# Norms by ScalarE square roots, cosine sums on GpSimd, and full-row products in a two-layer attention and FFN kernel

### What does this kernel compute?

```python
def _L0_xattn_ref(visual_features, text_features, Wv, bv, Wt, bt):     # cosines of projected tokens
    v = einsum('bsd,hd->bsh', visual_features, Wv) + bv
    t = einsum('bsd,hd->bsh', text_features, Wt) + bt
    dots = einsum('bih,bjh->bij', v, t)
    denom = maximum(norm(v)[:, :, None] * norm(t)[:, None, :], 1e-8)
    return dots / denom

x = x + _L0_xattn_ref(_layernorm(x), ctx_768, ...)      # x: 8 x 128 x 128
x = x + _L0_ffn_ref(_layernorm(x), ...)                 # integers of x by one maximum over ALL tokens; 4-bit weights by blocks of 32
x = x + _L1_xattn_ref(_layernorm(x), ctx_768, ...)      # 8 heads, softmax over the 1024 rows of the context
x = x + _L1_ffn_ref(_layernorm(x), ...)                 # 8 experts, top 2
```

### What was edited?

The norms are taken by ScalarE (`Sqrt`, out of PSUM) and inverted by VectorE, and so are the standard deviations of the second layer norm; GpSimd's powers for them are gone. GpSimd adds the cosines to `xs`, with one weight scaling between its two sums. The text rows are transposes instead of products; dot products of the two halves go to separate banks, and the first half no longer waits for the second. The order of work on ScalarE, VectorE and TensorE changes around these. ScalarE's second standard deviations are computed among its casts, the table of Sqrt is loaded first and that of Sigmoid later. The one-row products of the second attention become products over 97 rows with a stationary operand that is zero but for its last row. Three runs of fill products are longer.

```diff
-        WARM = {"first loads": 15, "second layer norm": (4, 4), "token integers": 7, "up scale": 24,
-                "quantisation": {2: 13, 3: 22, 4: 4}, "attention layer norm": 8,
+        WARM = {"first loads": 18, "second layer norm": (4, 4), "token integers": 7, "up scale": 24,
+                "quantisation": {2: 13, 3: 22, 4: 6}, "attention layer norm": 9,
...
+        def norms_of(k):
+            sums = ps[:, NSQ_BANKS[k], :].rearrange("p (g j h c) -> p g h j c", g=2, j=2, h=2)[:, :, :, :, 0]
+            return sums if k == 0 else sums[:, k - 1, :, :]
...  GpSimd
             rstd_pow(0)
             rstd_pow(1)
-            norm_pow(0)
-            norm_pow(1)
-            norm_pow(2)
...
-            pool.wait_ge(cos_added, 1)
+            def add_cosines(h):
+                pool.wait_ge(cos_ready, h + 1)
+                g.tensor_tensor(out=half(xs, h), in0=half(xs, h), in1=half(cosr, h), op=ALU.add).then_inc(cos_added, 1)
+            add_cosines(0)
             back_to_scale(0)
+            add_cosines(1)
             back_to_scale(1)
-            rstd_pow(2)
-            pool.wait_ge(cos_added, 2)
             back_to_scale(2)
-            rstd_pow(3)
...  TensorE
-                    i = mm(ps[:, 6 + g, j * P:(j + 1) * P], rn[:, 0, g * HB + j:g * HB + j + 1].to_broadcast([P, P]), ident[:, :],
-                           start=True, stop=True)
+                    i = tr(ps[:, 6 + g, j * P:(j + 1) * P], rn[:, 0, g * HB + j:g * HB + j + 1].to_broadcast([P, P]), ident[:, :])
...
-                        i = mm(ps[:, h, c], vT[rows_of(h), c], tT[rows_of(h), c], start=True, stop=True)
+                        i = mm(ps[:, 2 * g + h, c], vT[rows_of(h), c], tT[rows_of(h), c], start=True, stop=True)
...
-            squared_norms(vsq, range(0, 2), 2)
+            squared_norms(vsq, range(0, 2), 1)
+            text_rows(0)
             visual(1)
-            text_rows(0)
+            pe.wait_ge(t_ready, 1)
+            pe.wait_ge(norm_ready, 1)
+            dot_products(0)
             pe.wait_ge(vsq_ready, 2)
-            squared_norms(vsq, range(2, 4), 3)
-            pe.wait_ge(t_ready, 1)
-            pe.wait_ge(nsq_ready, 1)
-            dot_products(0)
+            squared_norms(vsq, range(2, 4), 2)
+            text_rows(1)
+            pe.wait_ge(norm_ready, 2)
             dot_products(1)
-            text_rows(1)
...
+            pe.wait_ge(cos_ready, 2)          # between the query and the value products of watt
...
-                    mm(o, ctxT_hi[C:CW, k], qT_hi[C:CW, cols(u)], start=False, stop=True).then_inc(st_ps, 1)
+                    mm(o, last_row[:, :], qT_hi[:, cols(u)], start=False, stop=True).then_inc(st_ps, 1)
...  ScalarE
-            nc.scalar.preload_act_table(ACT.Sigmoid)
+            nc.scalar.preload_act_table(ACT.Sqrt)
...
+            def norms(k):
+                act.wait_ge(nsq_ps, k + 1)
+                ...
+                af(out, norms_of(k), ACT.Sqrt, bias=nsq_min[:, 0:1]).then_inc(norm_ready, 1)
+            def deviations(g):
+                act.wait_ge(var_ready, 3 + g)
+                af(std[:, g * HB:(g + 1) * HB], mv[:, g * HB:(g + 1) * HB, 1], ACT.Sqrt).then_inc(std_ready, 1)
...
+            take_tokens(0)
+            af(tT[:, :], ps[:, 0, :], ACT.Identity, bias=s0("bt", P)).then_inc(t_ready, 1)
+            norms(0)
+            square_visual(0)
+            take_tokens(1)
+            norms(1)
+            norm_products(0, 2)
+            square_visual(1)
+            norm_products(2, HB)
+            weights_back(0)
+            norms(2)
+            weights_back(1)
+            norm_products(HB, NB)
             weights_back(2)
...          ctxT_hi, deviations(0), both casts of A, deviations(1), take_values(0)
             (then the two normalised blocks, take_weights(0), take_values(1), take_weights(1), take_weights(2))
...
                 af(xqT_hi[:, cols(h)], xnT[:, cols(h)], ACT.Identity, bias=minus_magic[:, 0:1]).then_inc(xqT_hi_ready, 1)
+            nc.scalar.preload_act_table(ACT.Sigmoid)
...  VectorE
+            v.memset(last_row[0:C, :].bitcast(fp32), 0.0)
+            v.memset(last_row[C:CW, :].bitcast(fp32), 1.0)
...
+            def reciprocal_norms(k):
+                dve.wait_ge(norm_ready, k + 1)
+                v.reciprocal(norm_place(rn, k), norm_place(norm, k)).then_inc(rn_ready, 1)
...
-                dve.wait_ge(dots_ps, 2)
+                dve.wait_ge(dots_ps, g + 1)
...
-            def add_cosines(g):
-                dve.wait_ge(cos_ready, g + 1)
-                v.tensor_tensor(half(xs, g), half(xs, g), half(cosr, g), ALU.add).then_inc(cos_added, 1)
+            def second_stats(g):
                 dve.wait_ge(cos_added, g + 1)
                 for b in range(g * HB, (g + 1) * HB):
                     i = token_stats(b)
                 link(i)
                 norm_stats(g * HB, (g + 1) * HB)
             cosines(0)
-            add_cosines(0)
+            reciprocal_norms(2)
+            weight_integers(2)
             cosines(1)
-            add_cosines(1)
+            second_stats(0)
+            second_stats(1)
...
-            dve.wait_ge(rstd_ready, 3)
-            for b in range(HB):
+            reciprocal_deviations(0)
+            for b in range(2):
+                normalise(b)
+            reciprocal_deviations(1)
+            v.scalar_tensor_tensor(out=nmr[:, NB - 2:NB], in0=mv[:, NB - 2:NB, 0], scalar=-1.0, in1=rstd[:, NB - 2:NB],
+                                   op0=ALU.mult, op1=ALU.mult).then_inc(nmr_ready, 1)
+            for b in range(2, HB):
                 i = normalise(b)
             i.then_inc(xn2_ready, 1)
-            dve.wait_ge(rstd_ready, 4)
-            v.scalar_tensor_tensor(out=nmr[:, NB - 2:NB], ...)
```

More of the change, by code:

```diff
@@ L63, in xattn_ffn_two_layers @@
         bstat, mv = sb("bstat", [P, NB, 9]), sb("mv", [P, NB, 2])
-        rstd, nmr = sb("rstd", [P, NB]), sb("nmr", [P, NB])
+        std, rstd, nmr = sb("std", [P, NB]), sb("rstd", [P, NB]), sb("nmr", [P, NB])
         ctx, ctxT = sb("ctx", [P, NB, C]), sb("ctxT", [C, T])
@@ L69, in xattn_ffn_two_layers @@
         small0, small1 = sb("small0", [P, small0_in.shape[1]]), sb("small1", [P, small1_in.shape[1]])
-        nsq, rn = sb("nsq", [P, 2, NB]), sb("rn", [P, 2, NB])
+        norm, rn, nsq_min = sb("norm", [P, 2, NB]), sb("rn", [P, 2, NB]), sb("nsq_min", [P, 1])
         wf_s, wf_rs = sb("wf_s", [P, NWB]), sb("wf_rs", [P, NWB])
@@ L80, in xattn_ffn_two_layers @@
         x3T = sb("x3T", [P, P])
+        last_row = sb("last_row", [CW, P], fp32r)
         max_cols = sb("max_cols", [P, NH, CW], fp32r)
@@ L133, in xattn_ffn_two_layers @@
         t_ps, tsq_ready, t_ready = sem("t_ps"), sem("tsq_ready"), sem("t_ready")
-        nsq_ps, nsq_ready, rn_ready, cos_ready = sem("nsq_ps"), sem("nsq_ready"), sem("rn_ready"), sem("cos_ready")
+        nsq_ps, norm_ready, rn_ready, cos_ready = sem("nsq_ps"), sem("norm_ready"), sem("rn_ready"), sem("cos_ready")
         cos_added = sem("cos_added")
@@ L144, in xattn_ffn_two_layers @@
         xn2_ready, xq_ready, xqT_hi_ready, xqT_lo_ready = sem("xn2_ready"), sem("xq_ready"), sem("xqT_hi_ready"), sem("xqT_lo_ready")
+        std_ready = sem("std_ready")
         nmr_ready, xn2_act, x_inv_ready, xq_act = sem("nmr_ready"), sem("xn2_act"), sem("x_inv_ready"), sem("xq_act")
@@ L171, in xattn_ffn_two_layers @@
         XQ_BANKS = (6, 5)
+        NSQ_BANKS = (1, 2, 4)
         Q_PARTS = ((1, 0, HH // 2), (2, HH // 2, HH // 2), (3, HH, HH))
@@ L200, in blocks, with norm_place @@
             return t[:, w * FC0:(w + 1) * FC0, :].rearrange("p c (n k) -> p (c n) k", k=BLK)
+        def norms_of(k):
+            sums = ps[:, NSQ_BANKS[k], :].rearrange("p (g j h c) -> p g h j c", g=2, j=2, h=2)[:, :, :, :, 0]
+            return sums if k == 0 else sums[:, k - 1, :, :]
+        def norm_place(t, k):
+            return t[:, 0, :] if k == 0 else t[:, 1, (k - 1) * HB:k * HB]
         @block.sync
@@ L227, in _ @@
             g.memset(plus_magic[:, :], MAGIC)
+            g.memset(nsq_min[:, :], NSQ_MIN)
             g.memset(minus_half[:, :], -0.5).then_inc(const_step, 1)
@@ L233, in rstd_pow @@
             def rstd_pow(k):
-                b = slice(k % 2 * HB, (k % 2 + 1) * HB) if k < 4 else slice(0, 1)
-                pool.wait_ge(var_ready, k + 1)
+                b = slice(k * HB, (k + 1) * HB) if k < 2 else slice(0, 1)
+                pool.wait_ge(var_ready, k + 1 if k < 2 else k + 3)
                 g.tensor_tensor(out=rstd[:, b], in0=mv[:, b, 1], in1=minus_half[:, b], op=ALU.pow).then_inc(rstd_ready, 1)
[L239 to L243, removed]
             g.memset(base_e[:, :], E1)
@@ L278, in _ @@
                             ).then_inc(ctx_split, 1)
-            rstd_pow(4)
+            rstd_pow(2)
             pool.wait_ge(ld["small1"], 16)
@@ L289, in _ @@
                                 op=ALU.subtract).then_inc(q_lo_ready, 1)
-            rstd_pow(5)
+            rstd_pow(3)
```

(105 more changed lines are left out.)

### What did one profiled run look like?

One profiled execution on the slowest core, in us unless ns is written; L12 is line 12 of the kernel. 1 busy time (PEld: TensorE's weight loads), 2 busy tenths in 40 slices (PEclk: granted clock), 3 DMA queues, 4 the chain that ended last, 5 costly groups with the idle time before them and its releaser, 6 DMA issues.

```text
span 114.7 us, 1889 instructions; the slowest of 8 cores (111.8 to 114.7 us)
## 1 busy us (share of the span) xinstructions
PE 105.2 (92%) x688; PEld 89.9 (78%) x688; DVE 83.4 (73%) x229; ACT 64.4 (56%) x129; POOL 22.1 (19%) x36
## 2 busy tenths in 40 slices
PE   5968999897999999987799999999999898999991
PEld 5935799795888999976677567777787497999990
DVE  5698889999999998997349577938875771664241
ACT  5006569747669999960043394694454802767440
POOL 7070848700880000000344000000000001100000
PEclk9999999999999999999999967999999999999888
DMA  2999999999300000000000000000000000000000
GB/s 67 249 290 298 316 338 343 340 320 319 133 6 3 0 0 0 0 6 0 0 0 3 0 0 0 0 6 0 0 0 0 0 0 0 6 0 0 0 0 23
DMA packets 1704, 8.78 MB, mean 77 GB/s; under 512 B 192, under 2 KB 576, under 8 KB 1312
## 3 DMA queue, kind: packets, MB, share of 16 engines
q1 hardware_dynamic: 1552, 8.61, 24.0%
q10 hardware_dynamic: 144, 0.07, 0.3%
HBM read 8.61 MB, written 0.07 MB: 76 GB/s over the span
## 4 chain that ended last, share of the span: by engine, by line
PE 58%; DVE 23%; ACT 5%; DMA 5%; issue 5%; SPq 1%; POOL 0%; DVEq 0%; ACTq 0%
PE ps L577 7%; PE ps L585 7%; DMA ctxT<-ctxT_dram 5%; DVE max_cols L1035 4%; PE ps L301 4%; PE ps L516 3%; PE ps L517 3%; PE ps L518 3%; DVE act L963 3%; PE ps L507 3%; PE ps L508 3%; PE ps L509 3%; PE ps L325 2%; PE ps L431 2%; DVE bstat L781 2%
## 5 line engine op out<-in xcount | busy, mean ns | idle before, releaser
L301 PE MATMUL ps<-ones 128*128 128x128 f32 x232 | 29.8, 287 | 1.2 <-POOL minus_half L228 1.2
L301 PEld LDWEIGHTS ps<-ones 128*128 128x128 f32 x232 | 28.9, 204 | 1.4 <-POOL minus_half L228 1.2
L237 POOL TENSOR_TENSOR rstd<-mv,minus_half 128x4 f32<-128x4 f32 (+1 forms) x6 | 5.3, 880 | 57.3 <-DVE mv L786 57.2
L749 ACT ACTIVATE E<-ps 128x512 f32<-128x512 f32 x16 | 9.7, 604 | 8.9 <-PE ps L509 8.1
L1044 DVE TENSOR_TENSOR P_lo<-E,P_hi 128x512 fp32r<-128x512 f32 x16 | 11.0, 690 | 4.8 <-ACT P_hi L751 4.5
L763 ACT ACTIVATE hid<-ps,small 128x128 f32<-128x128 f32 x32 | 9.2, 368 | 5.0 <-PE ps L577 5.0
L1035 DVE TENSOR_REDUCE max_cols<-ps 128x1 fp32r<-128x1024 f32 x8 | 9.4, 1218 | 3.5 <-PE ps L473 3.4
L577 PE MATMUL ps<-x4T,w 128*128 128x128 f32 x64 | 9.0, 286 | 0.4 <-ACT x4T L759 0.4
L585 PE MATMUL ps<-w,hid 128*128 128x128 f32 x64 | 9.0, 291 | 0.0
L577 PEld LDWEIGHTS ps<-x4T,w 128*128 128x128 f32 x64 | 8.1, 200 | 0.6 <-ACT x4T L759 0.6
L585 PEld LDWEIGHTS ps<-w,hid 128*128 128x128 f32 x64 | 8.4, 207 | 0.0
(11 more groups left out here) (187 smaller groups left out, 206.8 us busy)
## 6 DMA issues: line engine op xcount, KB each, us to landing
w<-w_dram SPq DMA_DIRECT2D x2, 2048.0 KB, 22.2
watt<-watt_dram SPq DMA_DIRECT2D x1, 1792.0 KB, 13.0
wf<-wf_dram SPq DMA_DIRECT2D x1, 576.0 KB, 7.6
xs<-x_dram SPq DMA_DIRECT2D x2, 256.0 KB, 4.1
b<-b_dram SPq DMA_DIRECT2D x1, 512.0 KB, 25.3
ctxT<-ctxT_dram SPq DMA_DIRECT2D x1, 384.0 KB, 6.0
ctx<-ctx_dram SPq DMA_DIRECT2D x1, 384.0 KB, 14.1
small<-small_dram SPq DMA_DIRECT2D x1, 88.0 KB, 12.9
```

The source lines that it names most:

```text
L301: mm(ps[:, bank, 0:P], ones[:, :], ones[:, :], start=True, stop=True)
L749: i = af(E[:, t, :], o, ACT.Exp, scale=SM_SCALE)
```

### What were the times without the change?

| | |
|---|---|
| median, lowest, highest of three runs | 118.53, 115.23, 119.52 us |
| profiled execution, its own time | 116.58 us |
| its span on the slowest core (core 5) | 114.7 us |
| spans of cores 0 to 7 | 112.2, 111.8, 114.1, 113.9, 113.6, 114.7, 114.6, 112.8 us |
| mean granted TensorE clock of cores 0 to 7 | 1.000, 1.000, 0.985, 0.985, 0.986, 0.971, 0.970, 0.988 |
| PE, DVE, ACT, POOL busy, core 5 | 105.2 (92%), 83.4 (73%), 64.4 (56%), 22.1 (19%) us |

### Faster or slower?

Run time went down by 0.67%.

The changed kernel takes 115.29 us, the median of 42 runs (114.69 to 119.89), where the kernel before takes 117.86 us over 42 runs (115.23 to 123.67). The ratio of the compared runs is 0.9933 with a 95% interval of 0.9911 to 0.9954: 0.7% faster, within 2%. The ratio leaves out the disturbed runs; the medians do not, and most runs of before lie high, so that the medians are 2.57 us apart.

What follows compares the result with a forecast made beforehand. A chain over VectorE, GpSimd and TensorE was taken to bound the first attention and second layer norm, TensorE the score stage. From 116.58 us, -0.2 - 1.6 + 0.1 gave 114.9 us, range 112.9 to 118.2.

Steps and rivals of the forecast that it cites:

- First stage: First attention and second layer norm: earlier statistics, mostly given back at reciprocals and the bias term; sum -0.2 us.
- the first cosines: First stage: square roots on ScalarE, reciprocals on VectorE and one-pass text transposes bring them about 0.7 us earlier.
- the second statistics: First stage: VectorE loses both sums of xs to GpSimd, so these statistics end about 0.6 us earlier.
- reciprocals and the bias term: First stage: two reciprocals of about 0.2 us each and the bias term ahead of the first half's end give the gain back.
- transposes: TensorE transposes that opened the second layer norm at 22.63 us start at most some 0.2 us earlier.
- the load of the Sigmoid table: First stage: the new table load, 1.28 us, fits into ScalarE's idle 1.43 us.
- GpSimd's sums of 128x512: First stage: GpSimd takes both sums of xs at an estimated 1.1 us each, the second behind one weight scaling.
- Score stage: Behind the one-row products four of eight cores fall in clock; 97 rows should mostly end this, -1.6 us on slow cores.
- Longer fills: Three fill runs grow by 3, 2 and 1 products of 0.11 us, mostly in waits: +0.1 us.
- The way to the slower side: Clock fall follows idle time and stays; TensorE also falls ahead of second layer norm: 119.0 us; slower by over 2% 0.10.

### Why the prediction had the main mechanism right and its size wrong

The time of 114.9 us was forecast and 115.29 us measured. The forecast change, 1.7 us against a profiled execution of 116.58 us, was too large: the ratio of 0.9933 is 0.8 us (0.0067 of 117 us). That 114.9 and 115.29 us lie close is in part luck: the forecast was counted down from one execution with falls on four cores, while all 42 runs before have a median of 117.86 us and a lowest of 115.23 us.

**The main cause.** The products with one row ahead of the first score tiles let TensorE's clock fall on some cores, and the change makes them products over 97 rows. With this alone done to the kernel before, the median goes from 116.16 to 114.84 us and the ratio is 0.993, close to the whole change's 0.9933 on another chip and to 0.9911 for the change without its longer fills on the same chip. With this alone undone in the changed kernel the median is 116.74 us, and the clock falls to 0.54 and 0.50 on a core right behind these products. Counted over all runs of the experiments, 38 of 46 executions of the kernel before had a core with a fallen clock, and 8 of 35 executions of the three kernels with full rows (full rows alone, the change with the old fill counts, the whole change). That these products bring the falls is shown in both directions. Whether it is their few rows or the pause of some 0.18 us that comes with them is not: full rows remove both.

**First stage: -0.2 us forecast, -0.28 us measured.** Most steps held: the first cosines 0.7 us earlier (0.91 us measured, counted from the text products on core 5 before and core 1 after), the second statistics 0.6 us earlier (0.60), most of it given back at reciprocals and the bias term, transposes at most 0.2 us earlier (0.09), and the load of the Sigmoid table inside ScalarE's idle time. Given back were 0.50 us: the reciprocals, forecast at 0.2 us each, hold up the chain for 0.10 and 0.12 us, the bias term takes 0.16 us, and the first half's normalisations, now in two runs, 0.12 us more. One term was mis-sized: GpSimd's sums of 128x512 took 1.58 and 1.26 us, not the estimated 1.1, and VectorE waited 0.44 us for the second; the chain of waits now runs through GpSimd for 4% of the span. VectorE does the same sum in 0.69 us. (The Trainium skill, GPSIMD Engine Reference, Engine selection, puts two-input elementwise work on GpSimd at about half VectorE's speed; 1.26 and 1.58 against 0.69 us agree.) One gain was not seen: 0.19 us at the maximum over the tokens, because the bias term and the wait for GpSimd's power no longer stand in VectorE's way to it. Without it the stage would have gained 0.09 us, so the closeness of -0.2 us is in part luck.

**Score stage: "as many columns, and the fall should mostly go: -1.6 us on the slow cores".** That the falls go with the one-row products was right, and the size of a fall too: fallen cores reached the expert stage 1.2 to 1.5 us late, one with a longer fall 3.0 us. The step that failed is this term in the sum: it was priced at a whole fall, -1.6 us, where the falls were worth about 0.4 to 0.6 us in the compared runs. The prediction took the fall of one execution and subtracted it whole from that execution's 116.58 us, as though every run that counts had one. In some runs of before no core falls (4 of 23 on one chip, at 115.0 us on average), and the best runs had been near 115 us all along (115.23 us is the lowest of 42). A cure for something that comes in some executions lowers the median by more (2.57 us) than the compared runs (0.8 us). How the 0.8 us divide: 0.43 us are the steady gain that the stages of core 0 show, and the rest, some 0.4 us, is inferred to be falls in the compared runs of before, since for those runs only the times are kept, and the longer first fills may take some of the steady gain back. On the chip of the first experiments it can be read: the compared runs of the kernel before average 115.60 us, those of them without a fall 115.01 us, so the falls are worth 0.59 us there.

**Also not foreseen:** the full-row products start sooner. Behind a full-height fill the first one-row product started 0.32 us after the fill's start, the first 97-row product 0.14 us after it, and this reaches the end: with full rows alone, core 0 ends 104.16 us after its text products instead of 104.38 us. (The Trainium skill, TensorEngine Tiling (Array Packing), Key Properties, says that a change of tiling mode drains TensorE. The 0.18 us would fit this; no run here varied the mode by itself.)

**Longer fills: +0.1 us forecast, not settled.** Counted from the start of the text products, the cores end at 103.94 to 104.02 us with the old counts and at 103.94 to 104.09 us with the longer ones, so the two later runs of fills cost nothing that can be seen. But that count starts behind the longest addition, the three products of the first fill. On three of eight cores of the changed kernel the chain of waits runs through this first fill (6.84 us on core 5), on one of eight in the changed kernel with the old counts and on none in the kernel before. The price was also too low: a fill product is two records of 0.11 us in the trace (twelve records in 1.50 us against eight in 1.06), so each added product takes about 0.22 us, and the "0.11 us" is half of one. In whole times, runs without a fall are 0.53 us under such runs of the kernel before with the old counts and 0.27 us under them with the longer ones, on two chips and with four such runs of the kernel before on each: a cost of some tenths is possible and not shown.

**The way to the slower side** was that the fall depends on idle time and stays, and that TensorE's longer wait ahead of the second layer norm brings another. The wait did grow, to 0.60 us on core 1 of the changed kernel from 0.43 us on core 5 of the kernel before (1.0 us was feared), and no core fell there. With two fills put into the 0.26 us of idle time ahead of the one-row products, 6 of 10 executions still had a fallen core and the ratio was 0.9987 (0.9904 to 1.007): the idle time is unlikely to be the main cause, though a part in it stays open.

### What carries over to other kernels?

Where cores of one program differ, compare their stages from an event that all share (here the first product on loaded data): a gain of 0.1 us on each core then stands clear of transfers that vary by 1.8 us. What the change does ahead of that event has to be looked at by itself, as the longer first fills show. When an execution shows a fallen clock on some cores, count over many executions how often it falls before pricing a cure from one of them. Look for products that use few rows right ahead of the fall; filling the same instruction up with zero rows cost no time here (0.94 against 0.96 us for three).

### What did the runs show of the hardware?

- Three products of 512 columns with one row, 0.96 us in all, were followed by a granted clock of 0.54 and 0.50 (that is the level of 1.2 GHz against 2.4 GHz) for three to seven microseconds while TensorE is busy without a pause; with 97 rows and the same columns (0.94 us) no such fall was in any of four profiles (32 cores) between 66 and 72 us. No run parts the few rows from the pause ahead of the products. The fall came on some cores of an execution and not on others with the same timeline. (The Trainium skill, TensorE: Matmul & The Clock Gate, Part 1, says that the activity monitor's window runs freely and is not tied to the start of the kernel; falls on four of eight cores at the same stage agree.)
- TensorE idle for 2.44 us behind 15 fill products was followed by a clock of 0.5 on one core of one execution, 2.5 us lost; an idle time of 2.70 us on a core of another kernel passed without a fall.
- On the chip of the first comparison, cores 4 to 7 show 0.82, 0.79, 0.81 and 0.81 at the end of the expert stage (106 to 113 us) in the changed kernel, 0.81 each in the kernel before, and in the changed kernel end 1.0 us behind cores 0 to 3, counted from their text products. (The same part of the Trainium skill has a limiter at 13/16 of the clock, 0.81, for a whole die once three of its cores run dense products; the rows agree in level and in taking the die together; that cores 0 to 3, with the same products, stay at 1.00 does not agree.) The change does not touch it.
- A table load on ScalarE took 1.28 us and hid in idle time.
